# One POOL memset of 64 words a partition behind the four indirect DMAs of each batch, in all five edge stages

## The diff under test

A new helper `pause` fills a new SBUF tensor of 64 words a partition with zeros, on POOL. It is called once in each batch, behind the four indirect DMAs, in all five stages: 1100 memsets. Each waits for the memset of the batch before it. Nothing reads the tensor, and the memset counts up a semaphore that only the next memset waits for.

```diff
+def pause(pool, c, paused, n):
+
+    if n:
+        pool.wait_ge(paused, n)
+    pool.memset(c.pause[:, :], 0.0).then_inc(paused, 1)
+
+
 def gather_rows(pool, c, table, ring, arrived, freed):
 
+    paused = c.semaphore(f"paused{len(c.used)}")
     for k in range(BATCHES):
...
         for u in range(U):
             index = c.gather_i[:, k * U + u:k * U + u + 1]
             pool.indirect_dma_start(ring[:, r, u, :], None, table, bass.IndirectOffsetOnAxis(index, 0)).then_inc(arrived[r], 16)
+        pause(pool, c, paused, k)
...
@@ stage_rows_by_src, POOL
+            paused = c.semaphore("rs_paused")
...
                                             bounds_check=SLOTS - 1, oob_is_err=False).then_inc(scattered[r], 16)
+                pause(pool, c, paused, k)
...
+        c.pause = sb(ctx, "pause", [P, 64])
```

## The program it belongs to

```python
# 0: attention                        # 1: edge MLP
alpha = (q[dst] * (k[src] + e)).sum(-1) / sqrt(d)
agg   = segment_sum(softmax_by_dst(alpha) * (v[src] + e), dst)
h     = relu(concatenate([x[src], x[dst], edge_attr]) @ W1.T + b1)
agg   = segment_sum(h @ W2.T + b2, dst)
# 2: filter                           # 3: gated, means both ways
agg   = segment_sum(c * (W(edge_attr) * h1[src]), dst)
a_in  = segment_mean(feat_in[src], dst)
a_out = segment_mean(feat_out[dst], src)
# behind each layer
x = layernorm(x + layer(x))
```

## The kernel as it stood

| what | value |
|---|---|
| time, median of 3 runs | 7603.72 us |
| the profiled execution, time / span | 7621.15 / 7619.4 us |
| busy POOL | 4937.0 us, 65% of the span |
| busy PE / DVE / ACT | 4144.0 / 3998.2 / 1172.3 us |
| indirect DMAs of the five stages | 4 x 220 in each, 4400 in all |
| granted TensorE clock, mean | 0.662 |
| DMA, mean over the span | 97 GB/s |

### Profiler output for the unedited kernel

One profiled execution on the slowest core, in us unless ns is written; L12 is line 12 of the kernel. 1 busy time (PEld: TensorE's weight loads), 2 busy tenths in 40 slices (PEclk: granted clock), 3 DMA queues, 4 the chain that ended last, 5 costly groups with the idle time before them and its releaser, 6 DMA issues. The chain is left out here.

```text
span 7619.4 us, 89502 instructions
## 1 busy us (share of the span) xinstructions
PE 4144.0 (54%) x21338; PEld 3267.2 (43%) x21338; DVE 3998.2 (52%) x10248; ACT 1172.3 (15%) x2430; POOL 4937.0 (65%) x5229
## 2 busy tenths in 40 slices
PE   4233333257743666666488888744444435555557
PEld 4122222146642444454255555533333335555544
DVE  7555554589986444444755555541011035555555
ACT  2100000000003111111344444331111100000003
POOL 1677777334333777776577777637777777777751
PEclk7555555566666888888677777765555557777768
DMA  2566666423322555555122222413233323333340
GB/s 87 130 169 169 169 166 170 92 80 96 96 56 62 144 142 140 141 143 92 45 69 68 69 68 69 58 53 77 77 76 77 77 71 102 101 103 101 103 64 17
DMA packets 608363, 740.81 MB, mean 97 GB/s; under 512 B 124392, under 2 KB 435569, under 8 KB 607869
## 3 DMA queue, kind: packets, MB, share of 16 engines
q1 hardware_dynamic: 452094, 389.34, 19.7%
q0 software_dynamic: 155776, 345.75, 19.0%
HBM read 539.56 MB, written 198.34 MB: 97 GB/s over the span
## 5 line engine op out<-in xcount | busy, mean ns | idle before, releaser
L678 POOL DMA_INDIRECT e_ring<-table,gather_i x1760 | 1784.3, 1014 | 569.7 <-issue 534.3
L678 POOL DMA_INDIRECT at_ring<-keys_values,gather_i x880 | 927.4, 1054 | 331.0 <-issue 243.7
L1558 POOL DMA_INDIRECT rows_by_src<-rs_out,key x880 | 857.7, 975 | 325.7 <-issue 261.9
L678 POOL DMA_INDIRECT bw_ring_f<-table,gather_i x880 | 880.2, 1000 | 274.1 <-issue 267.0
L777 PE MATMUL at_pq<-arena,at_hot_t 128*128 x2640 | 380.0, 293 | 878.7 <-DVE at_hot_t L788 877.8
L1533 PE MATMUL rs_ph<-nodes,rs_hot_t 128*128 x1760 | 451.3, 438 | 703.2 <-ACT rs_out L1545 651.2
L1249 PE MATMUL e_pa<-e_msg,e_hot 128*128 128x128 f32 x3520 | 633.8, 337 | 187.0 <-DVE e_msg L1293 179.0
L1533 PEld LDWEIGHTS rs_ph<-nodes,rs_hot_t 128*128 128x128 f32 x1760 | 388.7, 326 | 765.7 <-issue 765.6
L777 PEld LDWEIGHTS at_pq<-arena,at_hot_t 128*128 128x128 bf16 x2640 | 275.0, 104 | 983.8 <-issue 925.1
L1249 PEld LDWEIGHTS e_pa<-e_msg,e_hot 128*128 128x128 f32 x3520 | 562.9, 243 | 221.6 <-DVE e_msg L1293 212.0
L1522 DVE TENSOR_SCALAR rs_hot_t<-rs_rows,part 128x512 f32<-128x512 bf16 x220 | 114.4, 521 | 983.2 <-PE rs_ph L1533 967.5
(11 more groups left out here) (403 smaller groups left out, 8287.5 us busy)
## 6 DMA issues: line engine op xcount, KB each, us to landing
rows_by_src<-e_filler SPq DMA_DIRECT2D x220, 260.0 KB
bw_ring_r<-rows_by_src SPq DMA_DIRECT2D x220, 260.0 KB
edge_values<-at_ring SPq DMA_DIRECT2D x220, 256.0 KB, 3.1
as_ring<-edge_values SPq DMA_DIRECT2D x220, 256.0 KB, 2.6
at_rows<-local_rows SPq DMA_DIRECT2D x220, 128.0 KB, 4.4
e_rows<-local_rows SPq DMA_DIRECT2D x220, 128.0 KB
e_ring<-table,gather_i POOLq DMA_INDIRECT x1760
rs_rows<-local_rows SPq DMA_DIRECT2D x220, 128.0 KB, 3.4
```

What stands on the lines that cost most here:

```text
L678: pool.indirect_dma_start(ring[:, r, u, :], None, table, bass.IndirectOffsetOnAxis(index, 0)).then_inc(arrived[r], 16)
L1558: pool.indirect_dma_start(table, bass.IndirectOffsetOnAxis(place, 0), out[:, r, u, :], None, bounds_check=SLOTS - 1, oob_is_err=False).the ...
```

## Expected

The prediction took POOL to bound all five changed stages. 1100 batches at 0.03 + 0.16 = 0.19 us made 209 us, less about 20 absorbed, so about 190 us more: 7790 us, range 7630 to 7900 us.

## Measured

New time over old: 1.0031, so close to no change.

| | before | after |
|---|---|---|
| time, median of 19 runs each | 7611.22 us | 7638.51 us |
| ratio, 95% interval | | 1.0031 (1.0022 to 1.0041) |
| span of the profiled execution | 7619.4 us | 7631.4 us |
| busy POOL | 4937.0 us | 5127.7 us |
| granted TensorE clock, mean | 0.662 | 0.664 |

The ratio, taken from the means, is about 24 us; the medians lie 27.3 us apart, and the two profiled executions 12.0 us. It is a slowdown, small but clear of zero, an eighth of the 190 us that were forecast. POOL is busy for 190.7 us more, and the kernel is only 24 us longer, so most of the new work lies in time in which POOL had been idle.

A forecast was written before the change was run, and what follows sets the result against it.

The forecast's parts named there:

- the 190 us that were forecast: Whole kernel: about 190 us more, from 1100 x 0.19 = 209 us less about 20 us absorbed.
- That POOL bounds the five stages: All five changed stages: POOL runs DMA behind DMA, about 5.3 us a batch; extra time lengthens the kernel 1100 times.
- The memset's own time: Memset of 64 words a partition on POOL, once a batch: estimated at 130 to 190 ns.
- That the memset can begin at once behind a DMA: Behind each fourth indirect DMA: the gap belongs to preparing a DMA, so the memset starts about 0.03 us after its end.
- the 0.03 us: Between the fourth DMA's end and the memset's start: 0.03 us, as seen where arithmetic followed an indirect DMA.
- That the preparation of the next DMA begins only when the memset has ended: Gap between batches on POOL: the full 0.30 us follows the memset, so a batch grows by 0.19 us.
- The sum: All five stages: 0.03 + 0.16 = 0.19 us a batch, 1100 x 0.19 = 209 us, less about 20.
- About 20 us absorbed: Existing waits on POOL, such as 31.1 us of score gathers waiting for a store, take up about 20 us.
- The other side: Gap between batches: the next DMA is prepared while the memset runs, time about 7605 us; within 0.2% had chance 0.12.
- the partial overlap: Gap between batches: the memset runs partly beside the next DMA's preparation, giving values between; no chance of its own.
- The assumption: Gap between batches: preparation of the next DMA begins only when the instruction ahead has ended, 0.19 us more a batch.
- The chances and the range: Whole kernel: faster by over 0.2% 0.03, within 0.2% 0.12, slower by over 0.2% 0.85; range 7630 to 7900 us.

## Afterwards

### Why the prediction was wrong

The main cause of the measured outcome: most of the memset runs in a gap that POOL has anyway between two indirect DMAs. Without it, 0.30 to 0.31 us lie between the end of one and the start of the next. With the change's memset of 64 words they are 0.33 us: 0.17 us of memset and 0.16 us of idle time. The kernel pays the difference, some 0.025 us a batch, 1100 times: about 27 us, where the ratio of 1.0031 stands for 24 us. In the two traces the gaps of the five stages grew by 24.6 us.

- **That POOL bounds the five stages, and that whatever it loses in a batch the kernel loses:** right. With a memset behind each of the 4400 DMAs, in place of 1100 of them, the kernel took 116 us more than before. With 1024 words in a batch the gap grew by 0.825 us, and the scatter stage, where almost no DMA was ever stretched, went from 1124.4 to 1303.4 us from first to last DMA, which is 219 x 0.82 us. Where DMAs had been stretched beside DVE operations, part was given back: 755 us were measured of 907 us, and the DMAs took 133 us less.
- **The memset's own time, put at 130 to 190 ns:** right, 165 ns at the least and 170 ns in the median.
- **That the memset can begin at once behind a DMA:** right, and with nothing of the 0.03 us allowed for it.
- **That the preparation of the next DMA begins only when the memset has ended, so that a whole 0.30 us follows it:** this is the step that failed. Only 0.16 us follow a memset of 64, 256 or 1024 words; the other 0.14 us of the gap had passed beside it. The sum took 0.03 + 0.16 = 0.19 us where it should have been 0.17 + 0.16 - 0.305 = 0.025 us.
- **About 20 us absorbed, with the 31.1 us in which the gathers of the scores waited for a store as the example:** mis-sized, though by little. Only two of those 62 waits were longer than the usual gap, by 12.2 us together, and 11.0 us were left after the change: about 1 us was absorbed. The DMAs gave back another 6.9 us.
- **The other side, that the memset disappears in the gap and the time stays at about 7605 us:** not right either, since 24 us were lost, but nearer than the sum. What happened is the partial overlap that the prediction named as lying between. The trace before had nothing to decide by: it shows arithmetic 0.03 us behind an indirect DMA, but no indirect DMA right behind arithmetic (before the only four with a copy ahead, POOL waited 6 to 68 us). The assumption was made without a row, and all of the sum stood on it.
- **The chances and the range:** "slower by over 0.2%" had 0.85 and came true, but at 0.31%, and by another sum than the one that it stood for, so this is in part luck. The range of 7630 to 7900 us was drawn around the assumption; the median of 7638.51 us lies at its lower end.

The runs support this rule for the gap on POOL between two indirect DMAs: the memset's time plus 0.16 us, but never less than the 0.30 us that is there without it. One word a batch (0.12 us) left gap and time unchanged, ratio 0.9997. 64 words gave 0.33 us, 256 words 0.49 us with a ratio of 1.0192, and 1024 words 1.13 us with 1.0994. By the line through their durations the memset fills the free 0.14 us at about 30 to 36 words; an estimate, from 0.115 us + 0.83 ns a word. The wait in the change has no part in it: with one word behind every DMA, wait included, starts stood 1.250 us apart as before. The rule holds for the gap alone, and two other costs stand beside it. A gather behind a memset of 32 words or more takes 0.007 us longer (medians 0.951 and 0.944 us). And with a memset behind every DMA, whatever its width, POOL has up to 40 breaks of 0.2 to 2.2 us at fixed places, 28 to 29 us in all, whose cause stays open. So 32 words behind every DMA left the gap as it was and still gave 1.0064, about 49 us: the breaks are 28.6 us of it, and the longer gathers, 25 us by their distances, would make up the rest, though in the profiled execution fewer stretched DMAs offset them. One word behind every DMA gave 17 us, from 29 us of breaks less what fewer stretched DMAs gave back.

The records have to be read with care. Some memsets of 64 words in the scatter stage are recorded with 0.35 us, beside a one-hot operation of DVE, and still the DMA begins 0.33 us behind the one before. The recorded end of a POOL operation is thus not always what the next one waits for. The Trainium skill, "Perfetto Trace Analysis", section "GPSIMD Engine Instruction", says that an operation that writes is recorded up to the acknowledgement of its last bytes, and advises going by the distance from start to start; these rows agree. They don't settle it: with 256 words the memsets beside the same DVE operation were recorded with 0.51 us in place of 0.33 us, and there the next DMA did come later, 0.67 us behind the one before in place of 0.49 us. Why the one was without effect and the other not stays open. A first theory, that a memset is free up to 0.33 us, was built on the records of 0.35 us and fell when the memset had 256 words.

### What to carry to other kernels

Idle time called "issue" between two instructions isn't necessarily a serial cost that every further instruction adds to: ask which part of it an instruction of another kind can fill. Before adding up a new operation at its full length, look for a row that has just this sequence; if the trace has none, give both readings their chance, and let the forecast lie between them. A wait that the profile puts down to another engine isn't room in full either: only what is longer than the usual gap can be absorbed. Where one engine bounds a stage and another disturbs it, a pause also shifts their phases, and the stretched instructions can give some of the cost back.

### What the runs showed of the hardware that was not expected

- Between two indirect DMAs on POOL lie 0.30 to 0.31 us, of which some 0.14 us can be filled with a memset and 0.16 us cannot (idle behind memsets of 64, 256 and 1024 words: 0.16 to 0.17 us).
- A memset on POOL took 0.12 us for one word a partition, 0.17 us for 64, 0.33 us for 256 and 0.97 us for 1024: 0.83 ns a word. One of 128 words took 0.194 us, 0.03 us less than this line gives.
- An indirect DMA took 1.31 to 1.41 us in place of 0.94 us when a DVE operation on two SBUF operands stood over its start, in each of four batches looked at in the filter stage before the change, and 0.94 to 0.96 us in two batches with a memset of 1024 words, where it began some 0.3 us later. In the whole stage before the change 170 of the 176 DMAs with this operation over their start took over 1.2 us, and none of the 101 under a DVE addition with one operand in PSUM did. The Trainium skill, "GPSIMD Engine Reference", section 1, says that GPSIMD (POOL) contends with DVE for SBUF where a DVE instruction has two SBUF inputs; the rows agree, but that the port is the cause was not tested by itself.
- Behind a memset of 32 words or more, gathers last 0.949 us at the least in place of 0.938 to 0.942 us; scatters don't change. Why was not looked into.
- With a memset behind every indirect DMA, POOL stood idle for 0.2 to 2.2 us behind the 113th DMA of each stage and every 104th from there, 28 to 29 us in all, with 1, 32 and 64 words alike. Neither the kernel before nor the one with a memset in each batch has such breaks. The cause is open.
